# A graph attention layer and product-key attention heads: two heads in turns, one graph row per two tiles

**Profiler page.** One profiled execution on the slowest core, in us unless ns is written; L12 is line 12 of the kernel. 1 busy time (PEld: TensorE's weight loads), 2 busy tenths in 40 slices (PEclk: granted clock), 3 DMA queues, 4 the chain that ended last, 5 costly groups with the idle time before them and its releaser, 6 DMA issues.

```text
span 4640.0 us, 54979 instructions
## 1 busy us (share of the span) xinstructions
PE 2818.2 (61%) x14056; PEld 2100.2 (45%) x14056; DVE 3395.2 (73%) x12237; ACT 1871.2 (40%) x4101; POOL 3289.9 (71%) x3340
## 2 busy tenths in 40 slices
PE   4566666764667356754667356754667356754577
PEld 3545555543455234543455234543455234543455
DVE  4887776586777677776778677876778677877774
ACT  3555555542345233532345224532345124532344
POOL 0776655577777777777777777777777777777774
PEclk8777788876789668976789678976789578976789
DMA  2554343233333333333333333333333333333332
GB/s 70 144 136 130 101 111 102 74 105 105 106 106 106 106 105 105 106 107 105 106 105 107 106 105 106 105 107 106 105 106 107 105 106 106 105 108 108 109 109 67
DMA packets 173789, 490.13 MB, mean 106 GB/s; under 512 B 55021, under 2 KB 62827, under 8 KB 170123
## 3 DMA queue, kind: packets, MB, share of 16 engines
q0 software_dynamic: 159744, 436.42, 32.5%
q1 hardware_dynamic: 13706, 49.92, 4.2%
HBM read 484.42 MB, written 1.70 MB: 105 GB/s over the span
## 4 chain that ended last, share of the span: by engine, by line
POOL 51%; issue 21%; PE 14%; DVE 8%; ACT 5%; DMA 2%; POOLq 0%; SPq 0%; DVEq 0%; ACTq 0%
POOL gath L316 51%; PE psO L395 3%; PE psS L470 3%; PE psO L449 3%; DVE psV L939 2%; DMA gath<-in_kv_table,rowi 2%; PE psT L381 2%; DVE rneg L965 2%; ACT prow L560 1%; PE psT L430 1%; ACT pk L565 1%; ACT row L565 1%; ACT prT L515 1%; PE psS L407 1%; DVE part L874 0%
## 5 line engine op out<-in xcount | busy, mean ns | idle before, releaser
L316 POOL DMA_INDIRECT gath<-in_kv_table,rowi x3328 | 3288.3, 988 | 1301.1 <-issue 994.1
L939 DVE SCALAR_TENSOR_TENSOR psV<-gath,wmix,psV 128x256 f32<-128x256 f32 x2912 | 1391.4, 478 | 591.7 <-DMA gath<-in_kv_table,rowi 572.4
L449 PE MATMUL psO<-val,prT 128*128 128x128 f32 x5616 | 995.1, 337 | 1133.3 <-ACT prT L515 1133.3
L449 PEld LDWEIGHTS psO<-val,prT 128*128 128x128 f32 x5616 | 905.4, 246 | 1199.7 <-ACT prT L515 1054.4
L470 PE MATMUL psS<-keyT,qT 128*128 128x512 f32 (+3 forms) x1568 | 842.2, 688 | 144.7 <-ACT keyT L515 144.7
L515 ACT ACTIVATE prT<-psT 128x512 f32<-128x512 f32 (+3 forms) x979 | 510.8, 545 | 600.6 <-PE psT L430 460.8
L515 ACT ACTIVATE srow<-psS 128x512 f32<-128x512 f32 (+3 forms) x784 | 426.4, 552 | 555.8 <-PE psS L470 464.2
L470 PEld LDWEIGHTS psS<-keyT,qT 128*128 128x128 f32 x1568 | 307.9, 225 | 602.3 <-issue 300.6
L430 PE MATMUL psT<-ident,prow 128*128 128x128 f32 x2808 | 470.0, 302 | 0.0
L965 DVE TENSOR_REDUCE rneg<-srow 128x1 f32<-128x128 f32 (+12 forms) x208 | 403.9, 1942 | 16.2 <-ACT srow L515 16.2
L599 ACT ACTIVATE fexp<-fin,fneg 128x16 f32<-128x16 f32 x208 | 63.6, 306 | 807.9 <-DVE fneg L845 807.9
(11 more groups left out here) (122 smaller groups left out, 3559.7 us busy)
## 6 DMA issues: line engine op xcount, KB each, us to landing
gath<-in_kv_table,rowi POOLq DMA_INDIRECT x3328
row<-in_adj SPq DMA_DIRECT2D x13, 1455.6 KB, 9.2
pk<-in_adj SPq DMA_DIRECT2D x13, 1455.6 KB, 9.3
row<-in_adj SPq DMA_DIRECT2D x13, 207.9 KB, 10.5
pk<-in_adj SPq DMA_DIRECT2D x12, 207.9 KB, 10.6
out_x<-xs SPq DMA_DIRECT2D x25, 64.0 KB
pk<-in_wqpkT SPq DMA_DIRECT2D x1, 512.0 KB, 5.3
pk<-in_keysT SPq DMA_DIRECT2D x1, 512.0 KB, 7.5
```

The source lines that it names most:

```text
L316: pool.indirect_dma_start(gath[:, q, k, :], None, kv_table, bass.IndirectOffsetOnAxis(ap=rowi[:, q, k:k + 1], axis=0))\
L449: one = mm(psO[:, 0:D], prT[:, turn_parity(first, t, c), b * P:(b + 1) * P], val[:, j, :], start=(j == 0), stop=(j == t % NT))
L939: one = v.scalar_tensor_tensor(dst, gath[:, q, k, :], wmix[:, q, k:k + 1], kv_sum, ALU.mult, ALU.add)
```

**Timings so far.**

| what | value |
|---|---|
| median of the timed runs | 4633.4 us |
| the profiled execution's own time, its span | 4641.85 us, 4640.0 us |
| VectorE busy | 3395.2 us (73%) |
| GpSimd busy | 3289.9 us (71%) |
| TensorE matmul busy | 2818.2 us (61%) |
| ScalarE busy | 1871.2 us (40%) |
| first gather issued | at 113.5 us |
| gathers issued | 3328, median 947 ns, longest 4172 ns |
| chain that ended last | GpSimd 51%, issue 21%, TensorE 14%, VectorE 8%, ScalarE 5% |

**Computes.**

```python
def gnn(h, adj, W, a):
    Wh = h @ W
    e = Wh @ a[:128] + (Wh @ a[128:]).T
    e = jnp.where(e > 0, e, 0.2 * e)
    attention = softmax(jnp.where(adj > 0, e, -9e15), axis=1)
    return jax.nn.elu(attention @ Wh)

def ffn(x, Wq_pk, pk_keys, Wq, keys_table, values_table, Wo):   # 8 heads
    q = (x @ Wq).reshape(b, n, HEADS, DIM) * DIM ** (-0.5)
    # per head: two 128-way similarities, top 16 of each, top 16 of their sums
    kv_scores, indices = _pk(x, Wq_pk, pk_keys)
    ind = indices + head * 128 ** 2
    k = einsum('bnhk,bnhkd->bnhd', kv_scores, keys_table[ind])
    v = einsum('bnhk,bnhkd->bnhd', kv_scores, values_table[ind])
    attn = causal_softmax(einsum('bihd,bjhd->bhij', q, k))
    return einsum('bhij,bjhd->bhid', attn, v).reshape(b, n, -1) @ Wo

x = x + gnn(layernorm(x), adj, W, a)
x = x + ffn(layernorm(x), ...)
```

**Change tried.** Heads 0 and 1 now form one first section of 52 steps that alternate between them (step i is tile i//2 of head i%2), followed in the same section by the 26 steps of head 2; heads 3 to 7 run as before. Keys, values, query and output weights have two slots. A graph row takes two steps: its masks come last on VectorE in the even step, and its exponential last on ScalarE; it goes through TensorE in the odd step; it is ended and normalized at the start of the next even step. Each of the two long VectorE passes behind the 0/1 mask is cut into four instructions over a quarter of the row. Buffers are merged to make room: graph rows use three buffers (adjacency loads go out earlier), exponentials of scores are written in place, the weights of heads 2 to 7 for the similarity search are built late, in steps of the first section, and short tiles have score rows of their own.

```diff
+    DUO = 2 * NT
+    SHORT = NT - 3
+    PIECES = 4
-        keyT = sb("keyT", [P, NP])
-        val = sb("val", [P, NT, D])
+        keys = sb("keys", [P, 2, NP])
+        vals = sb("vals", [P, 2, NT, D])
-        srow = sb("srow", [P, NP])
-        prow = sb("prow", [P, 2, NP])
+        srow = sb("srow", [P, 2, NP])
+        short = sb("short", [P, 2, SHORT * P])
+        def duo(first, i):
+            return first and i < DUO
+        def tile(first, i):
+            if duo(first, i):
+                return i // 2
+            return (i - DUO) % NT if first else i % NT
+        def own(first, i):
+            return i % 2 if duo(first, i) else 0
+        def row_masked(first, i):
+            r = i // 2 + AHEAD
+            return r if first and i % 2 == 0 and r < NT else None
+        def row_turned(first, i):
+            r = i // 2 + AHEAD
+            return r if first and i % 2 == 1 and r < NT else None
+        def row_ended(first, i):
+            r = i // 2 + AHEAD - 1
+            return r if first and i % 2 == 0 and r < NT else None
...
 # TensorE, in a step
+                    if there(3):
+                        next_sims(i)
                     if there(0):
...
-                    if first and t + AHEAD < NT:
-                        graph_row(t + AHEAD)
+                    if r is not None:
+                        graph_row(r)
                     if there(-2):
-                        attend(t - 2)
-                    if first and t + AHEAD < NT:
-                        pe.wait_ge(q_ready, t + 1)
-                        turn_norm2(t + AHEAD)
-                    if first:
-                        next_sims(t)
+                        attend(i - 2)
+                    if e is not None:
+                        pe.wait_ge(q_ready, i + 1)
+                        turn_norm2(e)
                     if there(0):
-                        score(t, there(3))
+                        score(i, there(3))
...
 # ScalarE, in a step
-                    if there(-1) and t != 1:
+                    late = not first and i == 1
+                    if there(-1) and not late:
                         values()
+                    if e is not None:
+                        deviations(e + 1, slice(e, e + 1))
...
-                    if first and t + AHEAD < NT:
-                        row_out(t + AHEAD)
-                    if first and t + AHEAD + 1 < NT:
-                        row_weights(t + AHEAD + 1)
+                    if r is not None:
+                        row_out(r)
+                        if r + 1 < NT:
+                            row_relu(r + 1)
...
                         copy(oT[:, :], ps_ot).then_inc(ot_ready, 1)
+                    if m is not None:
+                        row_weights(m)
...
 # VectorE
-            def row_mask(r):
+            pieces = [(N * k // PIECES, N * (k + 1) // PIECES) for k in range(PIECES)]
+            def row_mask1(r):
+                row = row_of(r)
+                dve.wait_ge(adj_loaded[r % 3], 32 * (r // 3 + 1))
                 step(v.tensor_scalar(row[:, 0:N], row[:, 0:N].bitcast(i32), 0.0, MASKED, ALU.is_le, ALU.mult))
+            def row_mask2(r):
                 dve.wait_ge(g_relu, r + 1)
-                m = step(v.scalar_tensor_tensor(graph_e[:, 0:N], wh2[:, 0:N], ALPHA / (1.0 - ALPHA), graph_e[:, 0:N],
-                                                ALU.mult, ALU.add))
-                need(m)
-                m = step(v.tensor_tensor_reduce(out=row[:, 0:N], in0=graph_e[:, 0:N], in1=row[:, 0:N],
-                                                scale=1.0, scalar=LOWEST, op0=ALU.add, op1=ALU.max,
-                                                accum_out=row[:, N:N + 1]))
-                need(m)
+                e = edges_of(r)
+                masked[r] = [step(v.scalar_tensor_tensor(e[:, a:b], wh2[:, a:b], ALPHA / (1.0 - ALPHA), e[:, a:b],
+                                                         ALU.mult, ALU.add)) for a, b in pieces]
+            def row_mask3(r):
+                row, e = row_of(r), edges_of(r)
+                best = LOWEST
+                for k, (a, b) in enumerate(pieces):
+                    need(masked[r][k])
+                    to = row[:, N:N + 1] if k == PIECES - 1 else gtop[:, k:k + 1]
+                    m = step(v.tensor_tensor_reduce(out=row[:, a:b], in0=e[:, a:b], in1=row[:, a:b],
+                                                    scale=1.0, scalar=best, op0=ALU.add, op1=ALU.max,
+                                                    accum_out=to))
+                    need(m)
+                    best = to
-            def row_finish(r, between):
+            def row_end(r):
                 dve.wait_ge(h_exp, r + 1)
...
                 v.bn_aggr(mv[:, r, :], stat6[:, r, :]).then_inc(var_ready, 1)
-                between(3)
+            def row_norm(r):
                 dve.wait_ge(rstd_ready, r + 2)
-                if r >= 2:
-                    dve.wait_ge(norm2T_ps, r - 1)
-                normalize(r, hn2[:, r % 2, :]).then_inc(norm2_ready, 1)
+                if r >= 1:
+                    dve.wait_ge(norm2T_ps, r)
+                normalize(r, hn2[:, :]).then_inc(norm2_ready, 1)
...
 # VectorE, in a step
-                    if first and t + AHEAD + 1 < NT:
-                        row_mask(t + AHEAD + 1)
-                    if first and t + AHEAD < NT:
-                        row_denominator(t + AHEAD)
+                    if e is not None:
+                        row_end(e)
                     mix(0)
                     if there(1):
-                        r = weigh1(h * NT + (t + 1), 1 - q)
+                        k = weigh1(base + (i + 1), 1 - q)
                     mix(1)
                     if there(1):
-                        weigh2(r, 1 - q)
+                        weigh2(k, 1 - q)
+                    if e is not None:
+                        row_norm(e)
                     mix(2)
                     mix(3)
+                    if r is not None:
+                        row_denominator(r)
                     mix(4)
...
+                    if m is not None:
+                        row_mask1(m)
+                        row_mask2(m)
+                        row_mask3(m)
```

More of the change, by code:

```diff
@@ L231, in turn_parity, with base_of, chunk_base @@
-        def turn_parity(first, t, c):
-            return (tile_turn(0, True, t, c) if first else chunk0(t) + c) % 2
+            for i in range(DUO + NT if first else NT + 3 if last else NT):
+                yield i, lambda d, i=i: not (first and i + d < 0) and not (last and i + d >= NT)
+        def base_of(h, first):
+            return 0 if first else h * NT
+        def chunk_base(h, first):
+            return 0 if first else h * NCH
+        def duo(first, i):
+            return first and i < DUO
@@ new lines, in tile, with head_of, starts_head, scores_of @@
+        def tile(first, i):
[4 more added lines that the diff above has]
+            return i % 2 if duo(first, i) else 0
+        def head_of(h, first, i):
+            if duo(first, i):
+                return i % 2
+            return 2 + (i - DUO) // NT if first else h + i // NT
+        def starts_head(first, i):
+            return i in (0, 1, DUO) if first else i == 0
+        def scores_of(first, i):
+            if duo(first, i) and i // 2 < SHORT:
+                return short[:, i % 2, :]
+            return srow[:, i % 2, :]
@@ new lines, in chunks, with chunk0 @@
+        def chunks(first, i):
+            return chunks_of[tile(first, i)]
+        def chunk0(first, i):
+            if first:
+                return sum(chunks(first, k) for k in range(i))
+            return chunk_at[i % NT] + (i // NT) * NCH
+        def row_masked(first, i):
[4 more added lines that the diff above has]
+            return r if first and i % 2 == 1 and r < NT else None
@@ new lines, in row_ended, with weights_of @@
+        def row_ended(first, i):
+            r = i // 2 + AHEAD - 1
+            return r if first and i % 2 == 0 and r < NT else None
+        def weights_of(first, i):
+            h = i - (DUO - 5) + 2
+            return h if first and 2 <= h < H else None
+        row_turns, tile_turns = {}, {}
+        turns = 0
+        for r in range(AHEAD):
+            row_turns[r] = turns
+            turns += GC
+        for i in range(DUO + NT):
+            if row_turned(True, i) is not None:
+                row_turns[row_turned(True, i)] = turns
+                turns += GC
+            if i >= 2:
+                tile_turns[i - 2] = turns
+                turns += chunks(True, i - 2)
@@ L245, in _, with score_bank @@
+        def score_bank(first, i, c):
+            return psS[(chunk0(first, i) + i + 1 + c) % 2]
         @block.sync
@@ L263, in _ @@
[L263 to L273, removed]
@@ new lines, in load_wq, with load_wo @@
+            def load_wq(h, slot):
+                sp.dma_start(wq_now[:, slot, :], Wq[:, h * D:(h + 1) * D]).then_inc(wq_loaded[slot], 16)
```

(226 more changed lines are left out.)

260 lines of the change are left out of this document (122 added, 138 removed).

**Predicted.** It took VectorE and GpSimd as both nearly full in heads 0 and 1, GpSimd as the bound later: 117 + 1190 (pairs) + 3072 (six heads) + 50 (end) = 4429 us of span, some 4420 us timed, range 4340 to 4500 us.

**Effect.** Run time went up by 4.4%.

The change makes the kernel slower: 4839.35 us (median of 4 runs, 4834.95 to 4840.55) beside 4633.51 us of the kernel before, a ratio of 1.0442 with a 95% interval of 1.0424 to 1.0460. That is 206 us more.

What follows compares the result with a forecast made beforehand.

Steps and rivals of the forecast that it cites:

- The start: Before the first gather: stays near 117 us, with one more mask ahead and fewer weights to build.
- VectorE's work for a pair: Heads 0 and 1: two tiles and a graph row cost VectorE 2 x 14.9 + 10.8, about 41 us.
- The later heads: After the first two heads: six heads at 512 us each, 3072 us in all, bound by GpSimd's gathers.
- 3 us of wait left: Heads 0 and 1: VectorE's remaining wait per graph row for ScalarE's deviation, estimated at 3 us, against 6.9 us before.
- a pair was put at 46.5 us: Heads 0 and 1: two tiles with one graph row take 46.5 us; 23 of them make 1070 us.
- the last steps of the two heads: End of heads 0 and 1: three pairs without a graph row take 120 us.
- the step from span to time: Whole kernel: a span of 4429 us becomes some 4420 us timed.
- the right way to the other side: Heads 0 and 1: odd-step TensorE and ScalarE chain delays the deviation; pair 57 us, 4660 us in all; slower: chance 0.03.

**Why the prediction was wrong.**

It forecast 4420 us and a faster kernel; the kernel took 4839.35 us. What it said about the work held. The start stayed (first gather at 115.2 us). VectorE's work for a pair, two steps with one graph row, was put at 41 us, and a pair of 61.5 us with 20.6 us of waiting leaves that. The later heads kept their speed: the last 2450 gathers take 3065 us in the kernel after and 3067 us in the kernel before.

The step that failed is VectorE's wait for ScalarE's deviation of a row, which the normalization needs. It was put at "3 us of wait left" for each row, an estimate that came from no row of the trace, and with it a pair was put at 46.5 us. The deviation alone cost 13.3 us a row, and with the wait for the exponential in front of the row's end (5.7 us) and that for the row's sum (1.6 us) VectorE stood for 20.6 us. The pair took 61.5 us, and 23 x 15 = 345 us is most of the 419 us by which the forecast missed. Of the rest, some 24 us lie ahead of the first pair (the normalization from which the pairs are counted is at 141.1 us, and the sum lets them begin at 117) and some 10 us in the last steps of the two heads, whose long tiles stand back to back and took about 23 us each instead of 20. Some 31 us lie behind 1685.6 us, where head 2 begins and where the kernel before is no faster (3153 us to the end, beside 3165 us), and 10 us are the step from span to time, for which the sum takes off 9 us. The prediction saw that ScalarE reaches the deviation only after the odd tile's scores, but priced that as a short delay beside VectorE's work. It did not add up what ScalarE must do first. In a pair in the middle of the section, 37.6 us pass from the end of the masks (905.1 us) to the deviation (942.65 us): 3 us of the row's exponential, 5.3 us in front of the exponential of the 16 best scores (fexp), 12 us of graph row, 3 us of the next row's relu, then attention, softmax and scores. VectorE has one odd step, 16 us, to fill that time. The wait is the difference.

The main cause of the loss is this series of VectorE and the ScalarE and TensorE chain, made by where the change puts three things. The masks and the row's exponential come last in the even step, so the row can start only in the odd one. The row's end (its ELU, the sum with the input, the statistics) and its normalization are asked for first in the next even step, at the far end of the chain. And fexp, which waits for VectorE's search, stands on ScalarE ahead of the row's output, where the kernel before had it in head 0 behind the attention. The last two were moved in runs of their own; the place of the masks and of the row's exponential was not, so its share is argued from the chain and not measured. Moving only fexp behind the row's output gave back some 125 us (4721.97 us, ratio 1.0172 to the kernel before, where the change as it was had 1.0442). Moving only the row's end and its normalization, to the middle and the end of VectorE's search for the top 16, gave back some 193 us (4653.60 us, 1.0025). Both together gave back some 308 us (4537.43 us, 0.9778), more than the 206 us lost. Cutting the long passes into pieces was not it: without the cut the kernel took 4827.59 us (1.0400).

The prediction had named the right way to the other side, one chain of graph row, attention and scores that the next deviation waits for, at 57 us a pair and 4660 us in all, and gave it 0.03. Mechanism and place were right; the size was still too small. The 5.3 us in front of fexp were not in it and are about what was missing.

The idea behind the change, two heads' tiles to share the graph rows' time, is not refuted: with fexp and the row's end both moved it is 2.2% faster than before. A pair then takes 47.7 us, near the forecast's 46.5, although the row maximum of the scores still waits 106 us for ScalarE over the 23 pairs. Of the 117 us by which that kernel is still above the forecast 4420 us, only some 28 us lie in the pairs; the rest lies ahead of and behind them.

Part of the longer chain is TensorE's own. Matmuls of the graph row's output, before (113 to 1010 us; busy, mean ns):

```profile
L395 PE MATMUL psO<-Whx,prT 128*128 128x128 f32 x1298 | 176.7, 282 | 10.1 <-ACT prT L515 10.1
```

and after (115 to 1640 us):

```profile
L495 PE MATMUL psO<-Whx,prT 128*128 128x128 f32 x1286 | 210.8, 319 | 120.0 <-ACT prT L641 120.0
```

They took 319 ns instead of 282, while the granted clock, a mean of the levels 1.2 and 2.4 GHz, was 0.75 of full speed from 113.5 to 1725 us of the kernel after, and 0.80 over the same work, 113.5 to 1523 us, of the kernel before. TensorE was busy for 59% of that time instead of 64%. The Trainium skill says of this in "TensorE: Matmul & The Clock Gate", section "What's actually happening", that "the default state is throttled, and activity releases the throttle"; the trace agrees in direction, 0.75 at 59% beside 0.80 at 64%. With fexp and the row's end both moved the clock over the 23 pairs was 0.80 (138.7 to 1235.6 us) and the same matmuls took 305 ns, with no matmul changed, where the kernel after had 0.73 over its 23 pairs (139.7 to 1536.1 us). So the slower clock is at least in part a consequence of the waits. Which wait slows these matmuls is told by the two moves alone: with only fexp moved they took 303 ns and TensorE stood idle for 5.2 us in front of them instead of 120.0; with only the row's end moved they took 317 ns behind 121.6 us of idle time. They are slow where TensorE has stood waiting behind fexp. In busy time the difference is 14.5 us (210.8 to 196.3 us for all rows); how much of the 206 us the clock makes was not isolated.

**What to carry to other kernels.**

When work is spread over more steps, add up the chain on the in-order engines from the point where one engine hands over to the point where it needs the answer, and compare it with what that engine has to do in between; equal busy times say nothing about it. An instruction that waits for another engine holds up everything behind it on its own engine, so it belongs behind work that is ready, and a result is best asked for as late as its use allows. Look for such a wait by its releaser: 20 us of the 61.5 us that two tiles and a graph row took stood in VectorE's list of waits under one name, ScalarE.

**What the runs showed of the hardware.**

Gathers stretch under VectorE's long passes, and pieces let them in between. Timelines of VectorE's three passes over a graph row and, below them, of GpSimd's gathers (start, duration; a gather's is that of its issue), first with the two long passes put back into one piece each:

```profile
881.23 1.89 DVE L911 TENSOR_SCALAR srow<-srow 128x3327 f32<-128x3327 int32 x1
883.03 3.62 DVE L916 SCALAR_TENSOR_TENSOR srow<-wh,srow 128x3327 f32<-128x3327 f32 x1
886.68 3.62 DVE L925 CUSTOM_DVE_ANT_0 srow<-srow 128x3327 f32<-128x3327 f32 x1
...
882.15 1.78 POOL L419 DMA_INDIRECT gath<-in_kv_table,rowi  x1 [16.95 <-DVE rowi L1034]
884.24 3.23 POOL L419 DMA_INDIRECT gath<-in_kv_table,rowi  x1 [0.30 <-issue]
887.77 3.35 POOL L419 DMA_INDIRECT gath<-in_kv_table,rowi  x1 [0.30 <-issue]
891.43 0.95 POOL L419 DMA_INDIRECT gath<-in_kv_table,rowi  x1 [0.30 <-issue]
```

and then of the kernel after, with four pieces:

```profile
898.07 1.56 POOL L419 DMA_INDIRECT gath<-in_kv_table,rowi  x1 [0.31 <-issue]
899.94 1.57 POOL L419 DMA_INDIRECT gath<-in_kv_table,rowi  x1 [0.30 <-issue]
901.81 1.76 POOL L419 DMA_INDIRECT gath<-in_kv_table,rowi  x1 [0.30 <-issue]
```

A gather's issue took 3.2 to 3.4 us beside a pass of 3.6 us and 1.6 to 1.8 us beside pieces of about 1 us, where 0.95 us is usual. The two long passes read two operands from SBUF, and a gather reads its row numbers (rowi) there. The Trainium skill, "SBUF — State Buffer", section "Who interferes with whom", says that a VectorE instruction with two SBUF inputs contends with a GpSimd instruction that reads SBUF; the trace agrees, with the 3.2 to 3.4 us above. Two operands are not needed for it here: the first pass, which turns the 0/1 matrix into the mask and reads one operand, stretched the gather at 882.15 us to 1.78 us. And the end is regular: each of the three gathers ended 0.8 us after the pass in which it began (883.93 after 883.12, 887.47 after 886.65, 891.12 after 890.30), and so did all that began in such a pass, three for each of the 23 rows of that kernel's mixed section. The pieces help the gathers by what is seen here, but GpSimd had time to spare in this stage (in the kernel with the pieces it waited 419 us for row numbers over the 23 pairs), so the kernel gained nothing from it: the cut cost some 19 us instead.
